# Another order of the same steps in a two-layer gated cross-attention kernel on 8 cores

## Chip, cores and metric

One Trainium2 chip, 8 cores, each with the same program on its own 4 of the 32 batch items (256 tokens of 512 numbers). The time is the device time of the slowest core in microseconds. All data is float32.

## What is computed

Per batch item, `x` (64x512) goes through two layers, each with an attention over a context `c` (64x512) and a feed-forward part, each of these behind a layer norm and added to `x` with a tanh gate:

```python
# layer 0, attention: 16 heads x 4 "superposed" variants; q, k, v each mixed over the variants
q = LN(x) @ Wq.T + bq;  k = c @ Wk.T + bk;  v = c @ Wv.T + bv
q, k, v = (t + 0.1 * amp * einsum('bhsdi,hij->bhsdj', t, interference) for t in (q, k, v))
x += tanh(g) * (softmax(q k / sqrt(8)) v @ Wo.T + bo)
# layer 0, feed-forward: a linear map with 8 low-rank adapters, folded into one matrix
x += tanh(g) * (LN(x) @ (W.T + adapters) + bias)
# layer 1, linear attention: 8 heads, softmax of q over the features, of k over the tokens
x += tanh(g) * normed(context(softmax(k), v) applied to softmax(q))
# layer 1, feed-forward: a linear map plus the one low-rank expert that a gate picks
x += tanh(g) * (LN(x) @ W_up + expert)
```

## The kernel before

**Steps and orders.** The work of a core is cut into some 110 steps. The order of the steps on each engine is written out by hand in five lists at the top: `TENSOR` (L51), `VECTOR` (L58), `SCALAR` (L64), `GPSIMD` (L70) and `LOADS` (L74, the DMA issues of SyncE). Each engine runs a loop over its list, in that order and without looking ahead; between engines there are semaphores only. So a step that waits holds up everything behind it on its engine.

**PSUM.** `place_tiles` (L99) walks through `TENSOR` and gives each step's tile one of five regions: three wide ones of two banks and two narrow ones of one bank, always the one that was used longest ago (and that no later step still has to add to). A step may write its region when the tile before it there has been read. The regions follow from `TENSOR`, so another order changes them too.

**Names.** The first digit is a batch item (0 to 3) or a pair of them (0, 1), the second a half of the heads or columns.

| steps | what they do |
|---|---|
| kw, ch, cl | high part and rest of the layer 1 key weights (kw) and of the context (ch, cl), so that float32 products can be made from fast matmuls |
| kl, kt, kc | layer 1: key logits and their exponentials (kl), these transposed (kt), times the context (kc) |
| wh, wl; ah, al | high part and rest of the layer 0 weights (first digit 0: keys, 1: queries; second: half of the columns); of the transposed context (ah0, al0) |
| k; xt, q; v | layer 0 projections: keys in one step; x transposed and split (xt), queries q0, q1; values v0, v1 |
| km, qm, vm | keys, queries and values mixed over the variants; km and qm are split into high part (ScalarE, 8 instructions) and rest (VectorE, 8) |
| sm, mt, ss | rough scores and their row maxima (sm), the maxima transposed (mt), exact scores minus maxima, exponentials (ss) |
| w, wt, at, o | weighted values, transposed and divided (wt), transposed back (at), output projection (o) |
| ft, lf, f | feed-forward of layer 0: normed x transposed, adapters folded into the matrix (lf), the product (f) |
| ql, qs, qp, qt | layer 1 query logits with maximum, exponentials and sums, probabilities (GpSimd), transposed |
| vo, g, y, sq, rt | folded value and output weights, context of the keys, output, norms |
| ut, z, u, zt, ux | feed-forward of layer 1 with gate; out in halves |
| sx, n, i, b | sums for a layer norm; norm (first digit 0 to 3, second the pair); its inverse deviation (GpSimd); a bias added to x (GpSimd) |
| mx, bi, id, vx, lu, qw, uw | mixing matrices; gated biases; identity and masks; zeroing of the extended values (GpSimd memsets); scaled adapters; high part and rest of the layer 1 query weights and of W_up |

**What waits for what, around the change.**

- Step k (L1187) waits for the rest of the transposed context, `c_t_lo_ready` (al0, VectorE, L759), and ahead of each half of its 48 matmuls (L1012) for `weight_lo_ready[0][side]` (wl00, wl01: GpSimd, L480).
- al0 waits for ah0 (ScalarE, L932). On ScalarE, ah0 stands behind the exponentials of kl and the copies of kt (`plain_copy`, L339).
- q1 and q0 wait for wl11 and wl10 (GpSimd), these for wh11 and wh10 (ScalarE, L931).
- The row maxima of sm go through `max_twice` (a small copy on VectorE, L648) to the transpose mt (L1111), from there through `max_t` (VectorE, L658) to the last matmuls of ss (L1104).
- f0 (L1244) on TensorE needs ft0; on VectorE its sum (L681) needs i10 and b10. Then come n20 (L552), the split of x (L868, L687) and ql00.
- b10 (GpSimd, L513) waits for n10 (VectorE, L549).

Each `project_t` of step k is 24 matmuls:

```python
if k == "k":
    pe.wait_ge(c_t_lo_ready, 1)
    for side in range(2):
        pe.wait_ge(weight_lo_ready[0][side], 1)
        done = project_t(lambda n: tile[:, n // 2, columns(n % 2, TOK)], (2 * side, 2 * side + 1), wk_h, wk_l, c_t_h, c_t_l)
```

**Loads.** SyncE issues `LOADS` in order. The first of lb0 and la in the list waits for the end of k on TensorE; wf and wu wait for later steps. Everything behind such a wait is issued after it.

Of the kernel before, what the change touches and what calls it, by code (L numbers as in the profile page):

```python
# [48 lines left out]


TENSOR = """  # L51
kl00 kl01 kt00 kl10 kt01 kl11 kt10 kl21 kt11 k xt1 kt21 xt0 kl31 kc0 kl20 q1 kt31 kl30 kt20 q0 kt30 km v1 qm v0 kc1
sm00 vm0 sm01 mt00 ss00 sm10 vm1 mt01 sm11 mt10 ss01 ss10 w0 sm20 mt11 ss11 lf0 mt20 w1 wt0 sm21 wt1 sm30 lf1 at0 mt21
o0 ss20 ss21 mt30 sm31 ft0 w2 f0 mt31 ss30 ss31 w3 wt2 wt3 ql00 ql01 ql10 at1 qs00 o1 qs01 ql11 qt00 ft1 qs10 f1 qs11
vo g1 g0 qt01 qt10 qt11 ql20 ql21 ql30 qs20 qs21 ql31 qs30 y00 qt20 qs31 y01 sq0 qt21 qt30 qt31 rt0 y10 y11 ut0 sq1 z0
rt1 u0 zt0 ux00 ut1 ux01 z1 u1 zt1 ux10 ux11
""".split()
VECTOR = """  # L58
kw0 cl0 kw1 kl00 kl01 sx0 kt00 kl10 kl11 sx1 al0 n00 kl21 mx n01 xt1 bi k kl31 xt0 kl20 kl30 km qm sm00 id mt00 sm01
sm10 mt01 mt10 sm11 mt11 w0 sm20 mt20 lf0 wt0 wt1 sm21 sm30 mt21 lf1 o0 n10 mt30 sm31 w2 mt31 f0 n20 xl0 wt2 wt3 ql00  # L60
ql01 ql10 qs00 o1 n11 ql11 qs01 qs10 f1 qs11 n21 g1 g0 xl2 ql20 ql21 ql30 qs20 ql31 qs21 qs30 qs31 yn0 rt0 n30 yn1 z0
rt1 n31 ux00 ux01 z1 ux10 ux11
""".split()
SCALAR = """  # L64
kw0 ch0 kw1 ch1 kl00 ch3 kl01 ch2 kl10 kt01 ah0 kl11 kt10 kl21 kt11 xt1 wh11 th xt0 kl31 wh10 kt21 kc0 kl20 q1 kt31
kl30 kt20 q0 qw kt30 km v1 qm v0 vm0 kc1 ss00 lu vm1 ss01 ss10 ss11 w1 at0 ss20 ss21 ft0 ss30 ss31 xh0 w3 xh1 at1 qs00
uw qs01 ft1 qs10 qt00 qs11 vo xh2 qt01 xh3 qt10 qt11 qs20 qs21 qs30 y00 qs31 qt20 y01 sq0 qt21 qt30 qt31 y10 y11 ut0
sq1 uh0 zt0 ut1 uh1 zt1
""".split()
GPSIMD = """  # L70
cl1 cl3 i00 cl2 wh00 wl00 wh01 wl01 i01 b00 wl11 wl10 vx qw i10 b01 b10 i20 xl1 qp00 i11 b11 qp01 qp10 i21 qp11 xl3 uw
qp20 qp21 qp30 qp31 i30 ul0 i31 ul1
""".split()
LOADS = """  # L74
k1a c0a k1b c0b x1 const x0 c1 wk c_t part scalars biases wq lb0 q1 wv1 la lora_up wo wv wf wu wo1 gate
""".split()
CONTINUES = {"qs": "ql", "ux": "u", "mt": "sm"}
IN_FIRST_BANK = ("sq", "z", "zt")
# [1289 lines left out]
```

## Time and profile before

| | us |
|---|---|
| median of the timed runs | 158.28 (158.17 to 158.39) |
| the profiled execution, its own time | 157.0 |
| its span, first to last instruction, slowest core | 155.1 (the others from 154.2) |

In the timeline a row gives start, duration, engine, line, operation, what is written and read, count, and in brackets the idle time ahead of it with what ended it. In the chain a row is a piece of the one sequence of work that ended last. Matmuls overlap, so the distance from one start to the next says more than a duration.

### The profile page before, as it was taken

How to read it: one execution, taken by the hardware profiler on the slowest of the kernel's cores; microseconds unless marked ns; L12 is line 12 of the kernel's file. 1: busy time of each engine (PE TensorE's matmuls, PEld its weight loads, DVE VectorE, ACT ScalarE, POOL GpSimd, SP SyncE). 2: the span in 40 equal slices, each digit the busy share in tenths (PEclk: the TensorE clock that was granted, in tenths of full speed). 3: DMA queues.
4: the chain of work that ended last, by engine and by line, in shares of the span. 5: the costliest groups of instructions: out<-in, count | busy, mean ns of one | idle time of the engine just before them, and what ended most of it. 6: DMA issues, size and time to landing. Idle time of an engine off the chain costs nothing.

```text
span 155.1 us, 3135 instructions; the slowest of 8 cores (154.2 to 155.1 us)
## 1 busy us (share of the span) xinstructions
PE 140.4 (90%) x1202; PEld 105.2 (68%) x1202; DVE 103.1 (66%) x175; ACT 83.0 (53%) x137; POOL 58.8 (38%) x59
## 2 busy tenths in 40 slices
PE   7669599999999999999979997898979899999993
PEld 5346398659998738886646765556467566979791
DVE  0377895661306999747996945998785997366732
ACT  4447944569789954752112317173538557943210
POOL 3208993269330000000000802208857979423230
PEclk9999999999999999999999999999999999999999
DMA  2999920899100000070000003600000000000022
GB/s 83 215 319 222 260 85 0 190 260 330 55 0 0 0 0 2 4 253 21 0 4 0 4 0 104 220 4 2 0 0 4 0 2 0 6 0 0 1 71 68
DMA packets 4367, 10.81 MB, mean 70 GB/s; under 512 B 1248, under 2 KB 2272, under 8 KB 3584
## 3 DMA queue, kind: packets, MB, share of 16 engines
q1 hardware_dynamic: 4352, 10.61, 23.2%
q8 instruction: 10, 0.16, 0.4%
q14 instruction: 5, 0.04, 0.1%
HBM read 10.08 MB, written 0.52 MB: 68 GB/s over the span
## 4 chain that ended last, share of the span: by engine, by line
PE 65%; DVE 13%; POOL 9%; issue 5%; ACT 4%; DMA 2%; SPq 0%; ACTq 0%; POOLq 0%; DVEq 0%
PE ps_wide L1004 7%; PE ps_narrow L1018 6%; PE ps_narrow L1053 5%; PE ps_narrow L1196 4%; PE ps_narrow L1012 4%; PE ps_narrow L1158 4%; PE ps_wide L1097 3%; POOL wk_l L480 3%; DVE attn L672 3%; PE ps_narrow L1004 3%; PE ps_narrow L1073 3%; PE ps_wide L1276 3%; PE ps_wide L1084 2%; DMA c<-in_c_dram 2%; PE ps_wide L1035 2%
## 5 line engine op out<-in xcount | busy, mean ns | idle before, releaser
L492 POOL TENSOR_TENSOR rstd<-mv,eps 128x1 f32<-128x1 f32 x8 | 1.5, 189 | 53.8 <-DVE mv L540 53.7
L529 POOL TENSOR_TENSOR q_exp<-q_exp,q_rden 128x1024 f32<-128x1024 f32 x8 | 15.3, 1921 | 9.2 <-DVE q_rden L707 9.1
L886 ACT ACTIVATE ke<-ps_wide,neg_max_k 128x512 f32<-128x512 f32 x16 | 10.9, 688 | 10.4 <-DVE neg_max_k L618 10.4
L915 ACT ACTIVATE probs<-ps_wide 128x1024 f32<-128x1024 f32 x8 | 8.0, 1026 | 13.2 <-PE ps_wide L1104 13.2
L618 DVE TENSOR_REDUCE neg_max_k<-ps_wide 128x2 f32<-128x1024 f32 x8 | 9.8, 1220 | 7.5 <-PE ps_wide L1036 7.5
L924 ACT ACTIVATE q_exp<-ps_wide 128x1024 f32<-128x1024 f32 x8 | 8.1, 1023 | 7.9 <-PE ps_wide L1141 7.9
L1004 PE MATMUL ps_wide<-const,ke 128*128 128x128 f32 x64 | 8.4, 274 | 3.6 <-ACT ke L886 3.5
L610 DVE SCALAR_TENSOR_TENSOR kz_lo<-ps_wide,const,kz_hi 64x512 fp32r<-64x512 f32 x8 | 5.7, 747 | 7.8 <-ACT kz_hi L877 7.8
L1004 PEld LDWEIGHTS ps_wide<-const,ke 128*128 128x128 f32 x64 | 7.1, 140 | 5.5 <-ACT ke L886 3.5
L704 DVE TENSOR_REDUCE q_den<-q_exp 128x16 f32<-128x1024 f32 x8 | 9.7, 1208 | 1.3 <-ACT q_exp L924 1.2
L698 DVE TENSOR_REDUCE q_max<-ps_wide 128x16 fp32r<-128x1024 f32 x8 | 9.3, 1209 | 1.6 <-PE ps_wide L1133 1.6
L640 DVE TENSOR_REDUCE neg_max<-ps_wide 128x16 f32<-128x1024 f32 x8 | 9.7, 1218 | 0.2 <-PE ps_wide L1084 0.2
L1035 PE MATMUL ps_wide<-c_split,k_h 128*128 128x512 f32 x16 | 7.9, 496 | 1.5 <-DVE c_split L687 1.5
L1004 PE MATMUL ps_wide<-const,q_exp 128*128 128x128 f32 x64 | 8.2, 277 | 0.5 <-POOL q_exp L529 0.4
L1004 PEld LDWEIGHTS ps_wide<-const,q_exp 128*128 128x128 f32 x64 | 7.0, 142 | 1.9 <-ACT q_exp L924 0.8
L860 ACT ACTIVATE q_t<-ps_wide 128x1024 f32<-128x1024 f32 x8 | 7.9, 1024 | 0.4 <-PE ps_wide L1004 0.4
L658 DVE TENSOR_TENSOR max_t<-ps_wide,const 128x256 fp32r<-128x256 f32 x8 | 3.4, 424 | 6.6 <-PE ps_wide L1111 4.2
L1018 PE MATMUL ps_narrow<-wf_t,xn_t 128*128 128x512 f32 x16 | 7.4, 603 | 0.4 <-issue 0.4
L1158 PE MATMUL ps_narrow<-q_t,g_t 128*64 128x256 f32 x64 | 7.6, 383 | 0.0
L1053 PE MATMUL ps_narrow<-ke_t,c_t 128*64 128x512 f32 x32 | 7.3, 598 | 0.0
L1018 PE MATMUL ps_narrow<-wo_t,attn_t 128*128 128x512 f32 x16 | 7.3, 596 | 0.0
L462 POOL TENSOR_TENSOR c_split<-c,c_split 64x512 fp32r<-64x512 f32 x3 | 3.8, 1279 | 9.0 <-ACT c_split L868 8.8
(172 smaller groups left out, 391.1 us busy)
## 6 DMA issues: line engine op xcount, KB each, us to landing
wk_t<-in_wk_dram SPq DMA_DIRECT2D x1, 1024.0 KB, 8.6
wq_t<-in_wq_dram SPq DMA_DIRECT2D x1, 1024.0 KB, 13.0
wo_t<-in_wo_dram SPq DMA_DIRECT2D x1, 1024.0 KB, 8.3
wv_t<-in_wv_dram SPq DMA_DIRECT2D x1, 1024.0 KB, 10.9
wf_t<-in_wf_dram SPq DMA_DIRECT2D x1, 1024.0 KB, 5.9
wu_t<-in_wu_dram SPq DMA_DIRECT2D x1, 1024.0 KB, 6.3
biases<-in_biases_dram SPq DMA_DIRECT2D x1, 514.0 KB, 10.6
x<-in_x_dram SPq DMA_DIRECT2D x2, 256.0 KB, 4.9
```

Of the source, the lines that this page charges most:

```text
L529: signal(nc.gpsimd.tensor_tensor(*queries_and_denominators(buffer), ALU.mult), q_prob_ready[buffer])
L618: nc.vector.tensor_reduce(neg_max_k[:, b, 2 * u:2 * u + 2], region(step)[:], AX.X, ALU.max, negate=True).then_inc(kmax_ready, 1)
L640: own.link(nc.vector.tensor_reduce(neg_max[:, b, u], region(step)[:].rearrange("p a (x k) -> p (a x) k", k=S), AX.X, ALU.max, negate=True))
L698: nc.vector.tensor_reduce(q_max[:, buffer], region(step)[:].rearrange("p n (h d) -> p (n h) d", d=DH), AX.X, ALU.max, negate=True).then_in ...
L704: own.link(nc.vector.tensor_reduce(q_den[:, buffer], by_head(q_exp[buffer][:]), AX.X, ALU.add))
L886: exp = nc.scalar.activation(ke[:, u, jj], region(step)[:, jj], ACT.Exp, bias=neg_max_k[:, b, 2 * u + jj:2 * u + jj + 1], accum_out=den_k[ ...
L924: empty(tile_of(step), nc.scalar.activation(q_exp[buffer][:], flat(region(tile_of(step))[:]), ACT.Exp))
L1004: mm = nc.tensor.transpose(tile[:, columns(j)], src(j), ident)
L1018: mm = nc.tensor.matmul(tile, lhs[:, k, :], rhs[:, k, :], start=k == 0, stop=k == KC - 1)
L1035: nc.tensor.matmul(tile[:, jj], k1_h[:, j], c_split[:, b], start=True, stop=False)
L1053: mm = nc.tensor.matmul(tile[columns(b, S)], c_t[:, n, columns(2 * pair + b, S)], ke_t[:, b, n, :], start=n == 0, stop=n == KC - 1)
L1158: mm = nc.tensor.matmul(tile[columns(b, S), 0:D // 2], g_t[:, pair, b, j, :], q_t[:, b, j, columns(side, D // 2)], start=j == 0, stop=j == ...
```

## The change

Only the five lists change; each holds the same steps as before. The regions of PSUM that follow from `TENSOR` change with it. In the main:

- TENSOR: kl31 ahead of xt0, kl30 ahead of kt31; v0 and v1 exchanged around qm, and vm1 ahead of vm0; sm10 ahead of ss00, mt10 ahead of sm11; sm20 behind ss11; wt1 ahead of sm21; sm30 behind at0; mt31 ahead of f0; qs31 ahead of qt20.
- VECTOR: al0 and kl21 ahead of sx1; mx ahead of n00; xt0 ahead of kl31; id ahead of km; lf0 ahead of mt20; sm31 and w2 ahead of mt30; ql10 behind n11; z1 ahead of ux01.
- SCALAR: kt01 ahead of kl10, kl11 ahead of ah0, kt11 ahead of kl21; wh10 and wh11 exchanged; the copy kt31 ahead of kl30, q1 behind it; v0 ahead of qm, vm1 ahead of vm0; uw behind vo.
- GPSIMD: vx between wl11 and wl10, b00, b01 and b10 behind these and ahead of qw and i10.
- LOADS: x0 early, wv1 and x1 behind part; la, q1, wo1, wo, wv behind the wait for k, then lb0 and lora_up.

```diff
 TENSOR = """
-kl00 kl01 kt00 kl10 kt01 kl11 kt10 kl21 kt11 k xt1 kt21 xt0 kl31 kc0 kl20 q1 kt31 kl30 kt20 q0 kt30 km v1 qm v0 kc1
-sm00 vm0 sm01 mt00 ss00 sm10 vm1 mt01 sm11 mt10 ss01 ss10 w0 sm20 mt11 ss11 lf0 mt20 w1 wt0 sm21 wt1 sm30 lf1 at0 mt21
-o0 ss20 ss21 mt30 sm31 ft0 w2 f0 mt31 ss30 ss31 w3 wt2 wt3 ql00 ql01 ql10 at1 qs00 o1 qs01 ql11 qt00 ft1 qs10 f1 qs11
-vo g1 g0 qt01 qt10 qt11 ql20 ql21 ql30 qs20 qs21 ql31 qs30 y00 qt20 qs31 y01 sq0 qt21 qt30 qt31 rt0 y10 y11 ut0 sq1 z0
+kl00 kl01 kt00 kl10 kt01 kl11 kt10 kl21 kt11 k xt1 kt21 kl31 xt0 kc0 kl20 q1 kl30 kt31 kt20 q0 kt30 km v0 qm v1 kc1
+sm00 vm1 sm01 mt00 sm10 ss00 vm0 mt01 mt10 sm11 ss01 ss10 w0 mt11 ss11 sm20 lf0 w1 mt20 wt0 wt1 sm21 lf1 at0 sm30 mt21
+o0 ss20 ss21 mt30 sm31 ft0 w2 mt31 f0 ss30 ss31 w3 wt2 wt3 ql00 ql01 ql10 at1 qs00 o1 qs01 ql11 qt00 ft1 qs10 f1 qs11
+vo g1 g0 qt01 qt10 qt11 ql20 ql21 ql30 qs20 qs21 ql31 qs30 y00 qs31 qt20 y01 sq0 qt21 qt30 qt31 rt0 y10 y11 ut0 sq1 z0
 rt1 u0 zt0 ux00 ut1 ux01 z1 u1 zt1 ux10 ux11
 VECTOR = """
-kw0 cl0 kw1 kl00 kl01 sx0 kt00 kl10 kl11 sx1 al0 n00 kl21 mx n01 xt1 bi k kl31 xt0 kl20 kl30 km qm sm00 id mt00 sm01
-sm10 mt01 mt10 sm11 mt11 w0 sm20 mt20 lf0 wt0 wt1 sm21 sm30 mt21 lf1 o0 n10 mt30 sm31 w2 mt31 f0 n20 xl0 wt2 wt3 ql00
-ql01 ql10 qs00 o1 n11 ql11 qs01 qs10 f1 qs11 n21 g1 g0 xl2 ql20 ql21 ql30 qs20 ql31 qs21 qs30 qs31 yn0 rt0 n30 yn1 z0
-rt1 n31 ux00 ux01 z1 ux10 ux11
+kw0 cl0 kw1 kl00 kl01 sx0 kt00 kl10 kl11 al0 kl21 sx1 mx n00 n01 xt1 bi k xt0 kl31 kl20 kl30 id km qm sm00 mt00 sm01
+sm10 mt01 mt10 sm11 mt11 sm20 w0 lf0 mt20 wt0 wt1 sm21 lf1 mt21 sm30 o0 n10 sm31 w2 mt30 mt31 f0 n20 xl0 wt2 wt3 ql00
+ql01 qs00 o1 n11 ql10 ql11 qs01 qs10 f1 qs11 n21 g1 g0 xl2 ql20 ql21 ql30 qs20 ql31 qs21 qs30 qs31 yn0 rt0 n30 yn1 z0
+rt1 n31 ux00 z1 ux01 ux10 ux11
 SCALAR = """
-kw0 ch0 kw1 ch1 kl00 ch3 kl01 ch2 kl10 kt01 ah0 kl11 kt10 kl21 kt11 xt1 wh11 th xt0 kl31 wh10 kt21 kc0 kl20 q1 kt31
-kl30 kt20 q0 qw kt30 km v1 qm v0 vm0 kc1 ss00 lu vm1 ss01 ss10 ss11 w1 at0 ss20 ss21 ft0 ss30 ss31 xh0 w3 xh1 at1 qs00
-uw qs01 ft1 qs10 qt00 qs11 vo xh2 qt01 xh3 qt10 qt11 qs20 qs21 qs30 y00 qs31 qt20 y01 sq0 qt21 qt30 qt31 y10 y11 ut0
+kw0 ch0 kw1 ch1 kl00 ch3 kl01 ch2 kt01 kl10 kl11 ah0 kt10 kt11 kl21 xt1 wh10 th xt0 wh11 kt21 kl31 kc0 kl20 kt31 kl30
+kt20 qw q1 kt30 q0 km v0 qm v1 vm1 kc1 ss00 vm0 ss01 ss10 lu ss11 w1 at0 ss20 ss21 ft0 ss30 ss31 xh0 w3 xh1 at1 qs00
+qs01 ft1 qs10 qt00 qs11 vo uw xh2 qt01 xh3 qt10 qt11 qs20 qs21 qs30 y00 qs31 qt20 y01 sq0 qt21 qt30 qt31 y10 y11 ut0
 sq1 uh0 zt0 ut1 uh1 zt1
 GPSIMD = """
-cl1 cl3 i00 cl2 wh00 wl00 wh01 wl01 i01 b00 wl11 wl10 vx qw i10 b01 b10 i20 xl1 qp00 i11 b11 qp01 qp10 i21 qp11 xl3 uw
+cl1 cl3 i00 cl2 wh00 wl00 wh01 wl01 i01 wl11 vx wl10 b00 b01 b10 qw i10 i20 xl1 qp00 i11 b11 qp01 qp10 i21 qp11 xl3 uw
 qp20 qp21 qp30 qp31 i30 ul0 i31 ul1
 LOADS = """
-k1a c0a k1b c0b x1 const x0 c1 wk c_t part scalars biases wq lb0 q1 wv1 la lora_up wo wv wf wu wo1 gate
+k1a c0a c0b k1b x0 const c1 wk c_t part wv1 x1 scalars biases wq la q1 wo1 wo wv lb0 lora_up wf wu gate
```

## Rows read from the trace of the kernel before

**Rows 1.** The page, part 1: busy time, share of span, instructions.
```profile
PE 140.4 (90%) x1202; PEld 105.2 (68%) x1202; DVE 103.1 (66%) x175; ACT 83.0 (53%) x137; POOL 58.8 (38%) x59
```

**Rows 2.** Busy time by stretch: bounds, length, each engine's busy us, clock, DMA.
```profile
27.00:58.00 31.00, 31.00 (x184) 23.58 (x182) 17.02 (x25) 24.37 (x47) 9.90 (x7) 1.00 0.37 104
58.00:73.00 15.00, 15.00 (x243) 12.15 (x245) 10.51 (x20) 7.82 (x10) 0.00 (x0) 1.00 0.21 73
80.00:93.00 13.00, 13.00 (x152) 8.38 (x152) 9.09 (x15) 3.12 (x4) 3.45 (x5) 1.00 0.01 3
```

**Rows 3.** The chain that ended last: start, us, engine, tile, line.
```profile
8.00 0.43 PE ps_wide L1036
...
15.63 1.05 POOL wk_h L478
...
16.81 2.38 POOL wk_l L480
19.19 1.99 POOL wk_h L478
...
21.32 2.40 POOL wk_l L480
23.76 3.15 PE ps_wide L1012 x24
...
28.89 0.23 PE ps_wide L1036
...
29.58 3.58 PE ps_narrow L1053 x16
```

**Rows 4.** Timeline of ScalarE ahead of k: the exponentials kl10, kt01, ah0.
```profile
14.80 0.69 ACT L886 ACTIVATE ke<-ps_wide,neg_max_k 128x512 f32<-128x512 f32 x1 [0.99 <-DVE neg_max_k L618]
...
16.15 1.02 ACT L860 ACTIVATE ke_t<-ps_wide 128x1024 f32<-128x1024 f32 x1
17.05 1.06 ACT L934 ACTIVATE c_t_h<-c_t 128x1024 fp32r<-128x1024 f32 x1
```

**Rows 5.** Timeline of TensorE: kt01, first matmul of k, first behind k.
```profile
13.44 1.06 PE L1004 MATMUL ps_wide<-const,ke 128*128 128x128 f32 x8
...
20.42 0.39 PE L1012 MATMUL ps_wide<-c_t_h,wk_h 128*128 128x256 f32 x1
...
26.75 0.60 PE L1004 MATMUL ps_narrow<-const,xn 128*128 128x128 f32 x4
```

**Rows 6.** Timeline of VectorE: al0.
```profile
18.22 2.06 DVE L762 TENSOR_TENSOR c_t_l<-c_t,c_t_h 128x1024 fp32r<-128x1024 f32 x1 [0.71 <-ACT c_t_h L934]
```

**Rows 7.** Timeline of VectorE: a maxima copy, n10, sm31's copy, max_t, f0's sum.
```profile
80.28 0.18 DVE L648 COPY max_twice<-neg_max 128x32 f32<-128x32 f32 x1
...
84.88 0.51 DVE L549 TENSOR_SCALAR xn<-x,mv 128x512 f32<-128x512 f32 x1
...
87.36 1.21 DVE L648 COPY max_twice<-neg_max 128x32 f32<-128x32 f32 x1
...
91.37 0.42 DVE L658 TENSOR_TENSOR max_t<-ps_wide,const 128x256 fp32r<-128x256 f32 x1 [2.21 <-issue]
91.71 0.74 DVE L681 SCALAR_TENSOR_TENSOR x<-ps_narrow,gate_r,x 128x512 f32<-128x512 f32 x1
```

**Rows 8.** Timeline of GpSimd: b01 and b10; later qp21, qp30, qp31.
```profile
86.02 2.51 POOL L513 TENSOR_TENSOR x<-x,biases 128x512 f32<-128x512 f32 x2
...
127.98 5.78 POOL L529 TENSOR_TENSOR q_exp<-q_exp,q_rden 128x1024 f32<-128x1024 f32 x3 [0.58 <-DVE q_rden L707]
```

**Rows 9.** Timeline of TensorE: f0, mt31, first matmul of ql00.
```profile
87.46 3.70 PE L1018 MATMUL ps_narrow<-wf_t,xn_t 128*128 128x512 f32 x8
91.00 0.27 PE L1111 MATMUL ps_wide<-const,max_twice 128*128 128x128 f32 x1
...
96.55 0.48 PE L1132 MATMUL ps_wide<-q_h,x_split 128*128 128x512 f32 x1
```

**Rows 10.** Waits of TensorE: line, releaser, us in total, times, longest.
```profile
PE ps_wide L1004 <- POOL q_exp L529: 0.4, 1, 0.4
```

## The prediction

> **What bounds the kernel now.** I read the views in this order: busy time by engine, busy time by stretch, the chain that ended last, and then the timeline of each engine at the places the chain names.
>
> TensorE is busy 140.4 of 155.1 us [rows 1]. By stretches it is busy from end to end of 27 to 58, of 58 to 73 and of 80 to 93 us [rows 2]: there an order can give nothing by itself; what is late ahead of such a stretch is late behind it, and only a wait that a new order brings in can change it. Room lies in the first 27 us and in the short waits from 73 to 80 and behind 93 us.
>
> The first 27 us: the chain runs over GpSimd, which splits the key weights in four instructions, wh00, wl00, wh01, wl01, from 15.63 to 23.72, and then through the second half of k, 24 matmuls, 3.15 us from 23.76 on [rows 3]. k's first half began at 20.42 [rows 5], when al0 was done (18.22 + 2.06 = 20.28) [rows 6].
>
> Two of these rows are longer than their like: wh01 took 1.99 where wh00, the same instruction on the other half, took 1.05 [rows 3], and al0 took 2.06. al0 was issued while wl00 ran (to 19.19) and ended 1.09 behind it; wh01 took its 1.05 behind al0's end. So such VectorE and GpSimd instructions go one after the other. The copy of sm31's maxima shows the same: 1.21 us where one of its like took 0.18, and it ended at 88.57, just behind the two bias sums of GpSimd (86.02 + 2.51 = 88.53) [rows 7, 8].
>
> **Part by part.**
>
> *ah0 behind kt01, kl10 and kl11 (ScalarE), then al0 and k.* kt01's transposes begin at 13.44 and take 1.06 [rows 5], so its copy, now first, runs from 14.55 to about 15.5. The exponentials of kl10 began at 14.80 and took until kt01's copy at 16.15, so 1.35 a pair [rows 4]: kl10 now 15.45 to 16.80, kl11 to 18.15, ah0 to 18.15 + 1.06 = 19.2, where it ended at 18.1 before. al0 is ready at about 19.3. wl00 ends at 19.19 and wh01, next on GpSimd, waits for nothing: it is 0.1 ahead. Then al0 goes from 20.25 to 21.3, and wl01 starts behind it at 21.3, as it did (21.32). k starts at 21.4 instead of 20.42 and runs both halves without a wait: 24 matmuls took 3.0 from 20.42 and the second 24 took 2.99 (23.76 to the first transpose behind k at 26.75), so the next step starts at 27.3 to 27.4 instead of 26.75: **+0.55**. From both sides: were al0 ahead of wh01, k would start at 20.5 and wl01 end some 0.2 later: +0.2. Less than nothing is excluded, since k's second half waits for wl01 and nothing ahead of it on GpSimd moves. I take +0.55, as the 0.1 speaks for wh01.
>
> The page "SBUF — State Buffer" of the Trainium skill (section "Who interferes with whom") says which of the two goes first, where the rows only show that one waits: order of issue decides, the first holds the shared ports for its whole instruction. By it the sum is +0.55; by the rows alone it lies between +0.2 and +0.55.
>
> *Steps between k and sm00* cost nothing by themselves. q1 now needs wl11 behind wh11 behind xt0: transposes' end to q1's data is 0.6 of copying, 1.05 and 2.4 (like ah0 [rows 4] and wl01 [rows 3]), some 4.1; TensorE meanwhile has kc0, 3.58 [rows 3], and four matmuls of kl20, nearly 1.0. Cover gone: 0.4 to spare, a miss costs its size. vx's memsets then fit ahead of wl10, since q0 comes only some 5.5 us behind q1. kl30 ahead of kt31, the exchange of v0 and v1 and of vm1 and vm0, the early id, the later b00 and b01 lie beside a TensorE that is never idle there [rows 2].
>
> *sm, mt, w, lf up to o0.* The moved sm10, mt10, sm20, lf0 and sm30 are the same work in a stretch that TensorE fills; ahead of at0 VectorE has the same steps in both orders (mt20 behind lf0 instead of ahead). I take 0; from -0.2 (sm30 now fills a wait behind at0) to +0.2.
>
> *b10 and qw ahead of i10; mt31 ahead of f0.* n10 ends at 84.88 + 0.51 = 85.39, with the shift 85.95. Behind it GpSimd runs b10 and then qw, of the same shape, 1.25 each [rows 8]: to 88.55. The copy for sm31 is asked for at 87.36 + 0.55 = 87.9 [rows 7] and, as before, gets through when GpSimd is done: about 88.7. mt31, until now behind f0, waits for it; f0 starts at about 88.95 instead of 87.46: 0.95 beyond the shift. Given back: f0's matmuls ended at 91.16 [rows 9], but its sum on VectorE stood behind max_t of mt31 (91.37) and began at 91.71 [rows 7]; now nothing is ahead of it, and it follows 0.1 behind the matmuls: -0.45. So n20, xl0 and ql00 come **+0.5**. Bounds: were the copy not held up, f0 would start only 0.45 beyond the shift, and this part comes to 0. I take 0.5, since the row of 1.21 is this very copy behind such sums. i10 still ends ahead of f0's sum.
>
> *Behind ql00.* ql10 behind n11 lets qs00's sum start when its exponentials are there; the wait of 0.4 of qt00 for GpSimd [rows 10] shrinks: **-0.25** (from 0 to -0.4). The ql10 maximum then comes late for qs10, but f1 waits for ft1's copy as long. uw on ScalarE moves into the stretch behind vo, ahead of xh2, which waits for n21 anyhow. qs31 ahead of qt20 lets its exponentials start some 0.85 earlier (eight transposes, as [rows 5]), but the three products behind it run on GpSimd without a gap, 127.98 to 133.76 [rows 8], and qt31 needs the last: 0. z1 ahead of ux01 moves half an output, not the last: 0, at most +0.1.
>
> *Loads.* x1 and wv1 behind c_t: sx1 now stands behind al0 and kl21. wk and c_t come no later, as less stands ahead of them. wo1 ahead of wo and wv moves wv by some 2 us, and v0 is far off: 0.
>
> Sum: 0.55 + 0.5 - 0.25 = **+0.8**. The profiled execution of 157.0 becomes 157.8; the median of the timed runs, 158.28, stands 1.28 above it, so **159.1**.
>
> **Rivals.**
>
> *A. The collisions don't happen.* al0 gets ahead of wh01 (+0.2), the copy for sm31 isn't held (0), the rest -0.25: 158.2. For it: al0 and wh01 are 0.1 apart. Against: both collisions stand in the trace of before, only in another turn.
>
> *B. The gains add up (faster).* One mechanism: small VectorE and ScalarE work leaves the path of the tail. -0.45 from max_t, -0.4 from ql10, -0.85 from qs31 ahead of qt20, with the costs as in A (+0.2): -1.5, 156.8. It decides at qt31: only if GpSimd's products were not the limit there does qs31 bring anything. The gapless 5.78 speaks against it.
>
> *C. TensorE loses its clock ahead of k (slower).* The gap in front of k grows by 1.0 us. Early on, the same 128x512 matmul took 0.43 at 8.00 and 0.23 at 28.89 [rows 3], as 1.2 and 2.4 GHz would. If the gap brought the lower one back, the first 24 matmuls of k, 3.0 us, would double: 159.1 + 3.0 = 162.1. Against: shorter gaps in that stretch did not do it; the granted clock in the stretches behind reads 1.00 [rows 2].
>
> **How the numbers follow.** Forecast 0.58, A 0.24, B 0.10, C 0.08. The forecast's own range goes from 158.2 (+0.2, 0, -0.25) to 159.5 (+0.55, +0.5, +0.2). The whole range, with half of the way to B and of that to C, is 157.2 to 160.8. Faster or slower by over 2% (about what a measurement of this kernel can tell from no change) means under 155.1 or over 161.4: for the first two of B's kind would be needed, 0.03; for the second C, 0.07; within it 0.90.
>
> **What would show it.** Right: al0's row is again near 2 us and starts at about 19.3; k's first matmul near 21.4 and no wait between its halves; the first transposes behind k near 27.3; f0 at about 89, with mt31 and a wait of some 0.7 ahead of it; the copy for sm31 again near 0.9; f0's sum right behind its matmuls; ql00 near 97.6. Wrong: k's start before 21 or its matmuls at twice their spacing; a wait of q1 or q0 for GpSimd; a wait of v0 for wv's load; a tail (from the first y step to the end) that is shorter by over 0.5.

## The result, and the profile of the changed kernel

The changed kernel takes 161.23 us in the median of its runs, beside 158.17 for the kernel before on the same chip (the 158.28 of the table of before came from two runs): a ratio of 1.0188, with a 95% interval of 1.0152 to 1.0225. That is slower, by 3.1 us or 1.9%; the forecast was 159.1, and its range ended at 160.8. The profiled execution took 160.45 us, with a span of 158.6 on its slowest core. Ratios here compare undisturbed executions alone, and where an experiment had too few of them for an interval, the spans of its profiled execution stand instead.

The busy time of the slowest core of the changed kernel answers to [rows 1]. TensorE has 2.2 us more with the same 1202 instructions, so some of them ran longer:

```profile
PE 142.6 (90%) x1202; PEld 107.6 (68%) x1202; DVE 103.3 (65%) x175; ACT 83.3 (53%) x137; POOL 57.7 (36%) x59
```

The first view that tells something new is the one of the cores (span, mean granted clock of TensorE). In the kernel before all eight spans lay between 154.2 and 155.1 us. In the changed kernel:

```profile
core 0: 156.1 us, clock 0.987
core 1: 155.3 us, clock 0.995
core 2: 158.4 us, clock 1.000
core 3: 158.6 us, clock 0.974
core 4: 154.4 us, clock 1.000
core 5: 157.1 us, clock 0.987
core 6: 154.1 us, clock 1.000
core 7: 156.8 us, clock 0.989
```

Cores 4 and 6 are as fast as any core before, cores 2 and 3 are 3.3 us or more behind the slowest of before. All eight run the same program, and the time is that of the slowest. Which core that is changes: in its twelve executions the slowest span lies between 158.6 and 160.6 us, and it is found on seven different cores. So the question is what core 3 does that core 6 doesn't. The timeline of core 6 ahead of k and up to the first transposes behind it (start, us, engine, line, operation):

```profile
11.83 1.06 PE L1004 MATMUL ps_wide<-const,ke 128*128 128x128 f32 x8
...
12.93 1.03 ACT L860 ACTIVATE ke_t<-ps_wide 128x1024 f32<-128x1024 f32 x1 [0.73 <-PE ps_wide L1004]
...
16.50 1.08 ACT L934 ACTIVATE c_t_h<-c_t 128x1024 fp32r<-128x1024 f32 x1
...
17.53 1.05 POOL L478 CAST wk_h<-wk_t 128x1024 fp32r<-128x1024 f32 x1
17.68 1.98 DVE L762 TENSOR_TENSOR c_t_l<-c_t,c_t_h 128x1024 fp32r<-128x1024 f32 x1 [2.59 <-ACT c_t_h L934]
18.73 3.20 POOL L480 TENSOR_TENSOR wk_l<-wk_t,wk_h 128x1024 fp32r<-128x1024 f32 x1
...
19.76 0.35 PE L1012 MATMUL ps_wide<-c_t_h,wk_h 128*128 128x256 f32 x1 [1.45 <-issue]
...
25.59 0.60 PE L1004 MATMUL ps_narrow<-const,xn 128*128 128x128 f32 x4
```

The same of core 3:

```profile
13.29 1.31 PE L1004 MATMUL ps_wide<-const,ke 128*128 128x128 f32 x8
...
14.64 1.03 ACT L860 ACTIVATE ke_t<-ps_wide 128x1024 f32<-128x1024 f32 x1 [2.01 <-PE ps_wide L1004]
...
17.90 1.04 POOL L478 CAST wk_h<-wk_t 128x1024 fp32r<-128x1024 f32 x1
...
18.22 1.08 ACT L934 ACTIVATE c_t_h<-c_t 128x1024 fp32r<-128x1024 f32 x1
...
19.09 2.35 POOL L480 TENSOR_TENSOR wk_l<-wk_t,wk_h 128x1024 fp32r<-128x1024 f32 x1
...
19.40 3.12 DVE L762 TENSOR_TENSOR c_t_l<-c_t,c_t_h 128x1024 fp32r<-128x1024 f32 x1 [2.60 <-ACT c_t_h L934]
...
22.62 0.36 PE L1012 MATMUL ps_wide<-c_t_h,wk_h 128*128 128x256 f32 x1 [2.59 <-issue]
...
24.14 0.41 PE L1012 MATMUL ps_wide<-c_t_h,wk_h 128*128 128x256 f32 x1
...
29.93 0.60 PE L1004 MATMUL ps_narrow<-const,xn 128*128 128x128 f32 x4
```

Follow al0 (L762). On core 6 it is issued at 17.68, 0.15 behind the start of wh01 (L478), waits for that one's end at 18.58 and takes its 1.08 behind it; wl01 (L480), issued at 18.73, waits in turn, and is 3.20 long. On core 3 al0 is issued at 19.40, 0.31 behind the start of wl01, and ends at 22.52, 1.08 behind wl01's end at 21.44. So al0 has lost its turn to an instruction of 2.35 us. With wh01 done at 18.94 nothing else stood ahead of it: it would have ended at about 20.5 instead of 22.52, and k, which waits for it, begins some 2 us late. (In raw times k begins 2.86 later than on core 6, of which 1.46 lie ahead of kt01 already.) The page "SBUF — State Buffer" of the Trainium skill (section "Who interferes with whom") says that the order of issue decides who waits; both timelines agree, with 0.15 and 0.31 us between the two starts.

Why al0 came late to its turn stands at the head of the two lists. On core 3 kt01's eight transposes took 1.31 and ScalarE stood 2.01 us ahead of kt01's copy, 1.28 more than the 0.73 of core 6; the copy, kl10, kl11, ah0 and al0 follow from there in one line. Without that 1.28, al0 would have been issued at 18.12, ahead of wl01. The busy time by stretch has the granted clock beside it (bounds, length, busy us by engine, granted clock, DMA). Core 3:

```profile
10.00:14.40 4.40, 4.27 (x21) 3.81 (x21) 2.51 (x4) 2.59 (x6) 3.29 (x4) 0.61 0.95 292
...
24.20:27.30 3.10, 3.10 (x16) 3.10 (x16) 2.71 (x7) 0.94 (x4) 1.16 (x2) 0.50 0.00 0
...
32.00:60.00 28.00, 28.00 (x164) 21.41 (x164) 17.32 (x24) 23.06 (x46) 9.88 (x7) 1.00 0.33 105
```

Core 6:

```profile
8.00:14.00 6.00, 3.99 (x24) 3.00 (x24) 4.48 (x7) 5.11 (x12) 3.33 (x4) 1.00 0.97 276
```

Core 3 was granted the lower level (1.2 GHz) for most of kt00, kl10 and kt01; core 6 had 2.4 GHz throughout. Core 3 had it a second time in k, 24.14 to 27.35, where the matmuls stand 0.21 apart instead of 0.12: k takes 7.31 us to the first transposes behind it, on core 6 5.83. On core 2, the other core with a long span, kt00 and kt01 ran slow too:

```profile
11.60 1.94 PE L1004 MATMUL ps_wide<-const,ke 128*128 128x128 f32 x8 [1.18 <-ACT ke L886]
...
15.04 1.64 PE L1004 MATMUL ps_wide<-const,ke 128*128 128x128 f32 x8
```

Its mean clock of 1.000 doesn't speak against the lower level. The trace of this core has no clock row ahead of 16.28 us, and the views count a stretch without a row as full speed. Ahead of that row its matmuls of 128x512 stand 0.43 us apart, behind it 0.23; on core 3 they stand 0.43 apart where its rows show 1.2 GHz and 0.23 where they show 2.4.

The stretch that answers to the first of [rows 2] is full at 1.00 as before.

The sum for the slowest cores (spans to 0.1 us): before, k began at 20.42 and the transposes behind it at 26.75; on core 3 these are 22.62 (+2.20) and 29.93, so +0.98 more within k (in which the old wait between the halves, some 0.5, is gone and the lower clock costs 1.48). The rest of the span is 128.67 instead of 128.35: +0.32. Together 3.50, which is 158.6 less 155.1. The +2.20 understates the delay, as core 3 had begun kt00 1.18 earlier than core 6 of before (10.13 beside 11.31). Counted from kt00's transposes, k begins 12.49 behind them, beside 9.11 before and 10.06 on core 6 of the changed kernel.

The other collision that the forecast named, around f0, on core 3, with [rows 7 to 9] to set beside it:

```profile
88.58 1.29 POOL L513 TENSOR_TENSOR x<-x,biases 128x512 f32<-128x512 f32 x1 [44.01 <-DVE xn L549]
...
89.83 1.28 POOL L462 TENSOR_TENSOR q_l<-q,q_h 128x512 fp32r<-128x512 f32 x1
...
90.42 0.72 DVE L648 COPY max_twice<-neg_max 128x32 f32<-128x32 f32 x1
...
91.29 0.30 PE L1111 MATMUL ps_wide<-const,max_twice 128*128 128x128 f32 x1 [0.69 <-DVE max_twice L648]
...
91.52 3.67 PE L1018 MATMUL ps_narrow<-wf_t,xn_t 128*128 128x512 f32 x8
...
95.23 0.75 DVE L681 SCALAR_TENSOR_TENSOR x<-ps_narrow,gate_r,x 128x512 f32<-128x512 f32 x1 [2.84 <-PE ps_narrow L1018]
...
100.31 0.47 PE L1132 MATMUL ps_wide<-q_h,x_split 128*128 128x512 f32 x1
```

b10 and qw run on GpSimd from 88.58 to 91.11; the copy of the maxima, issued at 90.42, ends at 91.14; mt31 waits 0.69 for it, and f0 stands behind mt31. Counted from the first transposes behind k, to leave the start out, f0 is 61.59 (60.71 before), ql00 70.38 (69.80) and the last group of output matmuls 124.67 (124.55): late by 0.88, 0.58 and 0.12.

### The profile page after: what moved, and what is told of

Same layout as the page of the kernel before. It is cut to its first block, busy times and chain, and to the rows that moved or that the text cites. A ratio compares the mean times of both kernels' runs of the same rounds, so it can differ in the third digit from the quotient of the medians.

```text
span 158.6 us, 3135 instructions; the slowest of 8 cores (154.1 to 158.6 us)
## 1 busy us (share of the span) xinstructions
PE 142.6 (90%) x1202; PEld 107.6 (68%) x1202; DVE 103.3 (65%) x175; ACT 83.3 (53%) x137; POOL 57.7 (36%) x59
## 4 chain that ended last, share of the span: by engine, by line
PE 71%; DVE 13%; ACT 7%; issue 4%; DMA 2%; POOL 0%; SPq 0%; ACTq 0%; DVEq 0%
PE ps_narrow L1018 9%; PE ps_wide L1004 8%; PE ps_wide L1012 5%; PE ps_narrow L1053 5%; PE ps_narrow L1196 4%; PE ps_narrow L1012 4%; PE ps_narrow L1158 3%; PE ps_wide L1097 3%; DVE attn L672 3%; ACT ke L886 3%; PE ps_wide L1035 3%; PE ps_wide L1276 2%; PE ps_narrow L1073 2%; PE ps_wide L1036 2%; PE ps_wide L1026 2%
## 5 line engine op out<-in xcount | busy, mean ns | idle before, releaser
L513 POOL TENSOR_TENSOR x<-x,biases 128x512 f32<-128x512 f32 x4 | 5.1, 1282 | 44.0 <-DVE xn L549 44.0
L1004 PE MATMUL ps_wide<-const,ke 128*128 128x128 f32 x64 | 9.1, 291 | 3.5 <-ACT ke L886 3.5
L1004 PEld LDWEIGHTS ps_wide<-const,ke 128*128 128x128 f32 x64 | 8.0, 151 | 4.9 <-issue 2.5
L860 ACT ACTIVATE ke_t<-ps_wide 128x1024 f32<-128x1024 f32 x7 | 7.1, 1034 | 5.7 <-PE ps_wide L1004 3.5
L480 POOL TENSOR_TENSOR wq_l<-wq_t,wq_h 128x1024 fp32r<-128x1024 f32 x2 | 4.8, 2377 | 8.8 <-ACT wq_h L931 8.7
L1012 PE MATMUL ps_wide<-c_t_h,wk_h 128*128 128x256 f32 x16 | 5.3, 333 | 2.6 <-issue 2.6
## 6 DMA issues: line engine op xcount, KB each, us to landing
wq_t<-in_wq_dram SPq DMA_DIRECT2D x1, 1024.0 KB, 13.9
```

The costliest lines, as they stand in the source:

```text
L860: empty(step, nc.scalar.activation(dst, src, ACT.Copy))
L1004: mm = nc.tensor.transpose(tile[:, columns(j)], src(j), ident)
L1012: mm = nc.tensor.matmul(out(n), w[:, k, columns(n)], part[:, k, :], start=k == 0 and part is high and w is w_high, stop=k == KC - 1 and w ...
```

## The experiments

Theory L, as it stood after the two traces: which of al0 and wl01 comes first is decided anew on each core, by a few tenths of a us, and one core that loses sets the time. The first four kernels ask which part of the change brings al0 so late, the next three whether it is the turn and who deals it, two more ask for the price at f0, and the last two take both costs out. Their start (ah0, al0, wl01, k) is read on all eight cores. The first four ran on a chip on which the kernel before takes 160.56 us, so their spans are to be compared with each other alone; ratios are to the kernel before on the same chip.

**ScalarE's start undone.** The changed kernel with the first steps of ScalarE as before; everything else stays changed.

```diff
-kw0 ch0 kw1 ch1 kl00 ch3 kl01 ch2 kt01 kl10 kl11 ah0 kt10 kt11 kl21 xt1 wh10 th xt0 wh11 kt21 kl31 kc0 kl20 kt31 kl30
+kw0 ch0 kw1 ch1 kl00 ch3 kl01 ch2 kl10 kt01 ah0 kl11 kt10 kl21 kt11 xt1 wh10 th xt0 wh11 kt21 kl31 kc0 kl20 kt31 kl30
```

> The changed kernel with one thing undone: ScalarE has kl10, kt01, ah0, kl11, kt10, kl21, kt11 again as the kernel before. Theory L (al0 loses its turn): the 3 us come from al0 landing behind wl01 on some of the 8 cores, because ah0 now stands behind kt01's copy and two pairs of exponentials. Then this kernel has al0 behind wl00 and ahead of wh01 on all cores, as before: spans of the cores within 1 us of each other, first transposes behind k at 25.6 to 26.8 on all, ratio to the kernel before 0.99 to 1.005 (158.2 give or take 0.8). Rival R (the rest of the change, loads, f0 and the tail, costs it): still 160.5 to 161.5, ratio 1.015 to 1.02. Rival C (TensorE's clock alone): no change of the ratio either, since its matmuls ahead of k are the same.

Ratio to the kernel before 1.0006 (0.9967 to 1.0044): the loss is gone. On core 0 al0 is issued under wl00 again, as in [rows 3, 6], and so on all eight:

```profile
16.57 2.38 POOL L480 TENSOR_TENSOR wk_l<-wk_t,wk_h 128x1024 fp32r<-128x1024 f32 x1
...
17.96 2.06 DVE L762 TENSOR_TENSOR c_t_l<-c_t,c_t_h 128x1024 fp32r<-128x1024 f32 x1 [1.53 <-ACT c_t_h L934]
```

The spans miss what was expected of them: they lie 3.6 us apart, from 155.3 to 158.9. That isn't al0's doing, as k begins at 18.94 to 20.26 on all cores; behind it they take 129.8 to 132.4 us from the transposes to the end, at granted clocks of 0.960 to 0.982.

**ScalarE's start alone.** The kernel before, with nothing but those first steps changed:

```diff
-kw0 ch0 kw1 ch1 kl00 ch3 kl01 ch2 kl10 kt01 ah0 kl11 kt10 kl21 kt11 xt1 wh11 th xt0 kl31 wh10 kt21 kc0 kl20 q1 kt31
+kw0 ch0 kw1 ch1 kl00 ch3 kl01 ch2 kt01 kl10 kl11 ah0 kt10 kt11 kl21 xt1 wh11 th xt0 kl31 wh10 kt21 kc0 kl20 q1 kt31
```

> The kernel before with the start of ScalarE's order alone from the change (kt01 kl10 kl11 ah0 kt10 kt11 kl21). Theory L: this alone is the loss: some cores with al0 issued behind wl01 (its row 3 us long, k at 22 or later), the spans of the cores spread over 3 to 5 us, 160.5 to 161.5, ratio 1.012 to 1.022. Rival R: 158.3 to 158.8, ratio under 1.005.

Ratio 1.0143 (1.0080 to 1.0207): these few steps alone bring back most of the loss. One core of eight, core 0, has al0 behind wl01, and that one has a span of 161.0, the others 156.2 to 157.9. On core 0:

```profile
19.59 2.35 POOL L480 TENSOR_TENSOR wk_l<-wk_t,wk_h 128x1024 fp32r<-128x1024 f32 x1
19.74 3.27 DVE L762 TENSOR_TENSOR c_t_l<-c_t,c_t_h 128x1024 fp32r<-128x1024 f32 x1 [1.79 <-ACT c_t_h L934]
...
23.12 0.35 PE L1012 MATMUL ps_wide<-c_t_h,wk_h 128*128 128x256 f32 x1 [2.76 <-issue]
```

al0 missed its turn by 0.15 us, and k again takes 7.31 us to the transposes behind it.

**kt01 behind kl10 again, ah0 left behind kl11.** This was to show whether kt01's copy, now first on ScalarE, is what brings al0 late.

```diff
-kw0 ch0 kw1 ch1 kl00 ch3 kl01 ch2 kt01 kl10 kl11 ah0 kt10 kt11 kl21 xt1 wh10 th xt0 wh11 kt21 kl31 kc0 kl20 kt31 kl30
+kw0 ch0 kw1 ch1 kl00 ch3 kl01 ch2 kl10 kt01 kl11 ah0 kt10 kt11 kl21 xt1 wh10 th xt0 wh11 kt21 kl31 kc0 kl20 kt31 kl30
```

> The changed kernel with kt01's copy alone behind kl10 again; ah0 stays behind kl11. It tells apart the two parts of ah0's delay. Theory L with the low clock as its trigger (kt01's copy makes ScalarE wait for transposes that some cores run at the low clock): ScalarE no longer waits ahead of kl10, ah0 ends near 19.4 on every core, al0 comes behind wh01 or at the worst behind wl01 on few; 158.3 to 159.3, ratio 1.00 to 1.007, spread of the spans 1 to 2 us. If ah0 behind kl11 is enough for the loss: 160.5 to 161.5 as the change.

Four cores (0, 1, 2, 6) have al0 behind wl01, 2.71 to 2.92 us long, and spans of 159.3 to 161.7; the other four 156.9 to 158.2. There is no interval for the ratio (its four executions took 160.84 to 164.55 us), but the timeline is plain: al0 loses its turn with ah0 behind kl11 alone, and kt01's place is not what decides. So the first of the two outcomes expected did not come; the second did.

**The loads of before.** The changed kernel with the old order of loads.

```diff
-k1a c0a c0b k1b x0 const c1 wk c_t part wv1 x1 scalars biases wq la q1 wo1 wo wv lb0 lora_up wf wu gate
+k1a c0a k1b c0b x1 const x0 c1 wk c_t part scalars biases wq lb0 q1 wv1 la lora_up wo wv wf wu wo1 gate
```

> The changed kernel with the loads in the order of the kernel before. Theory L: no difference to the change, 160.5 to 161.5, ratio 1.015 to 1.02, since the place of al0 is set by ScalarE's order and the clock, not by a load. Rival D (the later k1b and the earlier x0 and c0b shift TensorE's start and with it who gets its turn): 158.2 to 159.2.

Ratio 1.007 (1.0021 to 1.0119), and cores 0 and 3 still have al0 behind wl01 (2.98 and 2.75 us long; spans 159.7 and 160.9). The loads are not what brings al0 late: with the old ones it still lost its turn on two cores of eight. The ratio is below the 1.015 to 1.02 expected, so the expectation missed there. The median of all ten executions, 163.53, is 1.0185 times the 160.56 of the kernel before, as large a loss as the changed kernel's; whether the new loads cost a part of it stays open.

**al0 always ahead of wl01.** One wait more on GpSimd:

```diff
                 if k == "wl":
+                    if n == [0, 1]:
+                        pool.wait_ge(c_t_lo_ready, 1)
                     signal(nc.gpsimd.tensor_tensor(*weight_low(pool, *n), ALU.subtract), weight_lo_ready[n[0]][n[1]])
```

> The changed kernel, with one wait more: GpSimd doesn't begin wl01 (the low part of the second half of wk) before al0 (VectorE's low part of c_t) has ended. The work is the same. Theory L (al0 loses its turn to wl01 on some cores, and the slowest core decides): with that turn taken away by hand, al0 takes 1.0 to 2.0 us on all 8 cores, k's first matmul comes within 2.2 us of al0's start on every core, no core has al0 above 2.1 us; a core whose ah0 is late still starts k late, but 1 to 2 us less so (at ah0's start + 2.2 to 3.2 instead of + 3.8 to 4.4); the ratio to the kernel before is 0.998 to 1.010. Rival (the late ah0, and not the turn, makes the loss): k still begins at 22.4 us or later on two or more cores, and the ratio stays at 1.014 to 1.022.

Ratio 0.9982 (0.9923 to 1.0042): the loss is gone with every order of the change kept. al0 takes 1.23 to 2.00 us on all eight cores, and k begins at 19.78 to 21.28. Core 0 had the lower clock in kt00 and kt01 (1.94 and 1.39 us for their transposes), al0 came late, and wl01 now let it go ahead:

```profile
18.78 1.08 ACT L936 ACTIVATE c_t_h<-c_t 128x1024 fp32r<-128x1024 f32 x1
...
19.95 1.23 DVE L764 TENSOR_TENSOR c_t_l<-c_t,c_t_h 128x1024 fp32r<-128x1024 f32 x1 [2.58 <-ACT c_t_h L936]
...
21.26 2.40 POOL L482 TENSOR_TENSOR wk_l<-wk_t,wk_h 128x1024 fp32r<-128x1024 f32 x1 [2.12 <-DVE c_t_l L764]
21.28 0.36 PE L1014 MATMUL ps_wide<-c_t_h,wk_h 128*128 128x256 f32 x1 [0.71 <-ACT ke_t L862]
```

k's start is 2.50 behind ah0's; on core 3 of the changed kernel it was 4.40. So the rival, that a late ah0 makes the loss by itself, falls. What each part costs can be read from kt00's transposes to k. On six cores of this kernel that is 10.04 to 10.07. On core 0 it is 10.95 and on core 6, whose kt00 took 1.94 as well, 10.42: the slow transposes alone cost 0.4 to 0.9. Cores with the same slow transposes that lost the turn had 12.71 (core 0 with the old loads) and 12.50 (core 0 with ScalarE's start alone): the turn is the other 1.8 to 2.1.

**wl01 always ahead of al0.** The same wait the other way round, so that every core loses:

```diff
                     dve.wait_ge(c_t_hi_ready, 1)
+                    dve.wait_ge(weight_lo_ready[0][1], 1)
                     nc.vector.tensor_tensor(c_t_l[:], c_t[:], c_t_h[:].bitcast(F32), ALU.subtract).then_inc(c_t_lo_ready, 1)
```

> The changed kernel, with one wait more: VectorE doesn't begin al0 before GpSimd's wl01 has ended, so that the unlucky turn is taken on every core. The work is the same. Theory L (the turn of al0 and wl01 is the loss): all 8 cores now do what the losing ones of the changed kernel did: wl01 2.35 to 2.40 us right behind wh01, al0 1.1 to 1.3 behind it, k's first matmul 1.2 to 1.4 us behind wl01's end, at 21.8 to 24.5; no core has a span under 156.0 us; the ratio to the kernel before is at or above the changed kernel's 1.0188, 1.015 to 1.030, and 0.015 to 0.03 above that with the opposite turn forced (0.9982). Rival (the turn costs nothing, the losing cores lose by their clock alone): ratio 0.995 to 1.008, as with the opposite turn.

Ratio 1.0315 (1.0267 to 1.0363), and all eight spans lie between 158.9 and 161.3. Between the two forced turns lie 3.3%, some 5.3 us, for the same work; the changed kernel, with three losing cores of eight in its profile, stands between them. The price was a little above the expected one and is more than the turn's alone: the forced wait holds up early cores too, and seven of eight cores also ran part of k at the lower clock (k took 7.1 to 8.4 us instead of 5.8). Core 2, where nothing early ran slow (kt01's transposes took 1.06):

```profile
16.93 1.08 ACT L935 ACTIVATE c_t_h<-c_t 128x1024 fp32r<-128x1024 f32 x1
...
19.16 2.34 POOL L480 TENSOR_TENSOR wk_l<-wk_t,wk_h 128x1024 fp32r<-128x1024 f32 x1
...
21.64 1.23 DVE L763 TENSOR_TENSOR c_t_l<-c_t,c_t_h 128x1024 fp32r<-128x1024 f32 x1 [6.12 <-POOL wk_l L480]
...
22.96 0.35 PE L1013 MATMUL ps_wide<-c_t_h,wk_h 128*128 128x256 f32 x1 [4.24 <-issue]
...
30.27 0.60 PE L1005 MATMUL ps_narrow<-const,xn 128*128 128x128 f32 x4
```

**Two matmuls more ahead of kt00.** They keep TensorE busy where it waits for kl00's exponentials; they write zeros to a region that nobody reads by then.

```diff
+                if step == "kt00":
+                    for _ in range(2):
+                        nc.tensor.matmul(ps["narrow0"][:, 0:TOK], z_sel[:, 0], flat(z_sel[:]), start=True, stop=True)
                 tile = region(tile_of(step))
```

> The changed kernel, with two matmuls more on TensorE ahead of the first transposes kt00, where it waits for a copy in the kernel before; they write to a region that nobody reads by then. Theory (the cores that lose are those on which TensorE runs kt01's transposes at the lower clock, which delays kt01's copy, kl10, kl11, ah0 and al0 in turn): busier ahead of kt00, TensorE runs them at 1.06 us on more of the cores, fewer than two cores have al0 above 2.1 us, ratio 0.998 to 1.010. Rival (the low clock comes by the core and the moment, whatever TensorE does there): again two to four cores with kt01's eight transposes at 1.3 us or more and al0 above 2.5 us, ratio 1.012 to 1.022.

In the profiled execution no core ran kt00 or kt01 slow (1.04 to 1.07 us), and none had al0 above 1.98; spans 154.7 to 157.2, and 158.96 us for the whole. For its time there is no interval, so that side stays open. Nor is it shown that the two matmuls took the slow transposes away: two of the eleven profiles without them, those of the kernel before and of ScalarE's start undone, have none either.

**mt31 behind f0 again.** The changed kernel, with these two steps of TensorE in their old order.

```diff
-o0 ss20 ss21 mt30 sm31 ft0 w2 mt31 f0 ss30 ss31 w3 wt2 wt3 ql00 ql01 ql10 at1 qs00 o1 qs01 ql11 qt00 ft1 qs10 f1 qs11
+o0 ss20 ss21 mt30 sm31 ft0 w2 f0 mt31 ss30 ss31 w3 wt2 wt3 ql00 ql01 ql10 at1 qs00 o1 qs01 ql11 qt00 ft1 qs10 f1 qs11
```

> The changed kernel, with mt31 behind f0 again on TensorE; the rest as changed. The prediction's term of +0.95 at f0, less 0.45 behind it: counted from the first transposes behind k (xt1), f0 begins 0.7 to 0.95 us earlier than in the changed kernel (61.56), at 60.6 to 60.9; ql00 comes 0 to 0.5 earlier (70.36), since f0's sum stands behind mt31's maximum again; the last output matmul at 124.5 to 124.7, as in both kernels. Rival (f0 is late by something else than mt31): f0 stays at 61.4 to 61.6.

From the transposes behind k, on core 2: f0 60.59 (61.56 to 61.59 in the changed kernel), ql00 69.67 (70.36 to 70.38), the last group of output matmuls 124.18 (124.64 to 124.67). The early part of the expectation holds; the last misses: of the 0.7 that ql00 comes earlier, 0.46 arrives at the end. Two cores (1 and 6) again had al0 behind wl01. There is one execution of this kernel and so no ratio; it took 158.42 us, with spans of 156.5 and 156.6 on these two cores and 156.6 on core 7, which kept its turn.

**qw ahead of b10, with ScalarE's old start.** One b sum less ahead of the copy for sm31:

```diff
-cl1 cl3 i00 cl2 wh00 wl00 wh01 wl01 i01 wl11 vx wl10 b00 b01 b10 qw i10 i20 xl1 qp00 i11 b11 qp01 qp10 i21 qp11 xl3 uw
+cl1 cl3 i00 cl2 wh00 wl00 wh01 wl01 i01 wl11 vx wl10 b00 b01 qw b10 i10 i20 xl1 qp00 i11 b11 qp01 qp10 i21 qp11 xl3 uw
```

> The changed kernel, with ScalarE's start of before (kl10, kt01, ah0, kl11, kt10, kl21, kt11) and GpSimd's b10 behind qw instead of ahead of it, so that one b sum less stands between n10 and the copy for sm31. Theory (that copy is held until GpSimd's sums end): the copy ends about 1.25 us earlier counted from xt1, f0 begins at 60.7 to 61.0 from xt1 instead of 61.56, ql00 at 69.8 to 70.1 instead of 70.36; al0 about 2 us on all cores, ratio 0.994 to 1.002. Rival (the copy is long for another reason): f0 stays at 61.4 to 61.6, ql00 at 70.3 to 70.4. If what comes late at ql00 is lost again by the end, the ratio is no other than the 1.0006 of the kernel with ScalarE's start alone undone, by more than 0.003.

On core 6 the copy takes 0.18 and mt31 waits 0.16:

```profile
84.33 1.28 POOL L513 TENSOR_TENSOR x<-x,biases 128x512 f32<-128x512 f32 x1 [41.24 <-DVE xn L549]
...
86.18 0.18 DVE L648 COPY max_twice<-neg_max 128x32 f32<-128x32 f32 x1
...
86.50 0.30 PE L1111 MATMUL ps_wide<-const,max_twice 128*128 128x128 f32 x1 [0.16 <-DVE max_twice L648]
```

f0 comes at 61.07 from the transposes (expected 60.7 to 61.0), ql00 at 69.86 and the last group of output matmuls at 124.16: 0.5 earlier than in the changed kernel at each. So it was GpSimd's sums that held the copy. The ratio to the kernel before is 0.9958 (0.9907 to 1.001), not to be told from 1 or from the 1.0006 with ScalarE's start alone undone.

**Both costs out.** The changed kernel with the wait of wl01 and with mt31 behind f0; then the same with the two matmuls more. The diffs are those above.

> The changed kernel with the two costs found taken out: GpSimd's wl01 waits for al0, and mt31 stands behind f0 on TensorE again. Theory: from xt1 to the end 128.0 us at full clock, as with mt31 back alone, instead of 128.5; k's start as in the kernel with the wait alone (19.8 to 21.3); so the two add up: ratio to the kernel before 0.9982 - 0.5/158 = 0.995 (0.991 to 0.999). Rival (the early gain is lost to the clock later, or the end to the outputs' DMAs): 0.998 to 1.004.

> The kernel of the line before with the two matmuls more ahead of kt00. Theory: these take TensorE's lower clock away from kt01's transposes on most cores, so ah0 starts at 16.5 to 17.9 on all cores and k at 20.0 to 20.9; the slowest core gains 0.3 to 0.6 us on the kernel without them: ratio 0.988 to 0.995. Rival (the two matmuls stand in the way of kt00, or the clock of that moment is not theirs to change): ratio equal to that without them within 0.002, or above.

Ratios 0.9983 (0.9945 to 1.0021) and 0.9984 (0.9954 to 1.0014): no different from the kernel before, or from each other. The two gains are there core by core: in the first, from the transposes behind k to the end of the span, 127.98 to 128.25 on five cores; but cores 0, 3 and 6 have 129.5, and the slowest is one of these, core 3, with a granted clock of 0.86 from 140 us to the end. In the second, k begins at 20.04 to 21.13 on all cores, and the slowest is core 1, with 129.69 behind the transposes and a granted clock of 0.85 at the end:

```profile
140.00:156.00 16.00, 13.04 (x82) 11.33 (x81) 7.53 (x24) 2.18 (x5) 3.63 (x5) 0.85 0.10 34
```

The first ratio lies in the ranges of both the theory and the rival, the second above what the theory gave. In both profiles the slowest core lost some 1.5 us to the lower clock near the end; but so did cores 0 and 5 of the changed kernel (130.07 and 130.03 behind the transposes, 128.46 to 128.65 on its other cores). That the early gain brings the later loss, as the first rival had it, is therefore not shown. No version clearly beats the kernel before.

## Why the prediction was wrong

*The step that failed* is the turn of al0: "wl00 ends at 19.19 and wh01, next on GpSimd, waits for nothing: it is 0.1 ahead. Then al0 goes from 20.25 to 21.3, and wl01 starts behind it", with bounds of +0.2 to +0.55. On core 6, as on cores 0, 1, 4 and 5, this is just what happened: wh01 was 0.15 ahead, k began 7.93 behind kt01's transposes (forecast 7.96, before 6.98), and the transposes behind k came 13.76 behind them (forecast 13.9, before 13.31). But the argument asked only how near al0 was to the instruction ahead of its turn, and not how far it was from the one behind. al0 was issued 1.05 ahead of wl01 on core 6, and a delay on ScalarE above that gives the turn away. The order before had 1.06 more in hand: al0 came 1.41 behind wl00's start [rows 3, 6], on core 6 of the changed kernel 2.47. The upper bound should have been al0 behind wl01, and it should have been asked for eight cores: each takes its own turn, and the worst one counts. On the twelve cores below that lost it k began 12.48 to 12.71 behind kt00's transposes, 2.4 or more later than the 10.05 of a core that kept it. Forcing the turn both ways (0.9982 and 1.0315) shows that this is the loss; what the rest of the five lists gives or costs lies within the interval of 0.9923 to 1.0042.

*What deals the turn.* In the five kernels with ah0 behind kl11 and no forced turn and no added matmuls, 12 of 40 cores had kt00's or kt01's transposes above 1.2 us, and exactly these 12 had al0 behind wl01. On seven of the 12 the trace has rows of 1.2 GHz over these steps. On the other five its first clock row comes only behind kt00's start, at 13.72 to 16.28 us, and ahead of that row the matmuls have the spacing of the lower level; on each of the 28 cores that kept the turn the first row lies ahead of kt00. With the two added matmuls slow transposes came on none of 16 cores. With ScalarE's old start they cost time but not the turn: in the kernel with qw first, five cores had them, k began 9.84 to 10.57 behind kt00's transposes instead of 9.11, and al0 was still issued 0.6 us or more ahead of wl01. That the clock deals the turn is therefore well supported; what makes the level differ between cores at that moment stays open. The forecast read the 0.43 of a 128x512 matmul [rows 3] as the lower level, and that holds: these matmuls stand ahead of the first clock row of that trace, 9.72 us. What it didn't look at was how close this level came to kt00 on the other cores of before: on core 4 the first clock row comes at 10.51 and kt00 at 10.98, 0.47 later.

*Rival C*, held at 0.08, was part of the result: on core 3, k ran partly at the lower level behind a gap of 2.59 us. It cost 1.48 instead of 3.0, and it came with the lost turn and not with the gap that the forecast itself made: behind 1.45 us, on cores 0, 1, 4, 5 and 6, k ran at full speed.

*f0* was right in mechanism. The copy was held (0.72 for 0.9), mt31 waited 0.69 for 0.7, f0 was late by 0.88 for 0.95, its sum followed its matmuls by 0.04. Given back was 0.54 at the sum, where 0.45 was forecast, but 0.3 at ql00, which in both traces starts right behind the transposes of wt3 on TensorE; so ql00 was late by 0.58 for 0.50. Behind ql00 0.46 came back where 0.25 was forecast; the wait of [rows 10] for GpSimd, 0.4, is gone, and 0.3 of one for ScalarE's exponentials stands in its place, so most of the 0.46 came from elsewhere, and no row here shows where:

```profile
PE ps_wide L1004 <- ACT q_exp L924: 0.3, 1, 0.3
```

*The steps between k and o0* cost nothing: k's mixing step km is 16.67 from the transposes (16.65 before), o0 52.53 (52.65). Whether the loads cost nothing, as forecast, isn't settled.

Rival A fell, as both collisions happened, and of rival B's gain in the tail only the 0.46 came. Two slips of the working change nothing: by its own rule, half of the way from 158.2 to B's 156.8, the range would begin at 157.5 instead of 157.2, and wh01 in [rows 3] ended 0.90 behind al0, not 1.05.

## What to carry to other kernels

Where two engines take turns, a slack has two sides: write down how far the moved instruction is from the turn ahead and from the one behind it, and price the loss of either. With one program on several cores the time is the worst of as many draws, so read the margin on all cores, not on the slowest of one execution. Where the margin is about 1 us and the wrong turn costs about 2, one wait that fixes the order is safer than a good chance: here it brought the ratio back to 0.9982.

## What the hardware showed beyond that

- The lower level of TensorE's clock in the first 15 us falls on different steps from core to core of one execution: core 3 of the changed kernel had it in most of kt00, kl10 and kt01 (0.61 granted in the mean from 10.0 to 14.4), core 6 in none of them, and core 6 of the kernel before, by the spacing of its matmuls, in kl00 and kl01.
- A granted clock of 1.00 in a view is no reading where the trace has no clock row. Core 6 of the kernel before, in the stretch that holds kl00 and kl01, ran its matmuls of 128x512 0.43 us apart, as at the lower level, and the view says 1.00; the first clock row of that trace is at 9.72 us:

```profile
6.40:9.50 3.10, 3.10 (x7) 2.43 (x8) 1.39 (x2) 0.14 (x1) 1.28 (x1) 1.00 1.00 269
```

- A gap ahead of k does not by itself decide the clock behind it. On cores 3 and 7 of the changed kernel the gaps were 2.59 and 2.61 us; k took 7.31 on the one and 5.83 on the other.
- A VectorE copy of 128x32 values, 0.18 us by itself, took 0.72 beside GpSimd's difference for qw, and the long differences of the key weights 3.20 instead of 2.35 when they stood behind al0.
